# A z tile's sixteen units summed in five bursts of 4, 3, 3, 3 and 3 instead of four bursts of 4

## The diff under test

The sizes of a z tile's bursts become a list. The burst of a unit, its first and last unit, the count that a burst waits for and the burst that frees a slot of `product` are worked out from that list. Over the kernel there are 120 bursts instead of 96. What is summed, and by how many matmuls, stays.

```diff
-BURST = 4
+
+BURST_SIZES = (4, 3, 3, 3, 3)
 ZGROUPS = 64
 ZFULL = 4 * NU // ZGROUPS
...
-BURSTS = NU // BURST
-ZBURSTS = BURSTS // ZFULL
+ZBURSTS = len(BURST_SIZES)
+BURSTS = ZFULL * ZBURSTS
...
+def burst_units(k):
+
+    tile, b = divmod(k, ZBURSTS)
+    first = tile * (ZGROUPS // 4) + sum(BURST_SIZES[:b])
+    return first, first + BURST_SIZES[b]
+
+
+def burst_of(v):
+
+    return next(k for k in range(v // (ZGROUPS // 4) * ZBURSTS, CHUNKS * BURSTS) if v < burst_units(k)[1])
...
-            if u % BURST == BURST - 1:
-                due.append((users + LAG, ("burst", (c * NU + u) // BURST)))
+            k = burst_of(c * NU + u)
+            if c * NU + u + 1 == burst_units(k)[1]:
+                due.append((users + LAG, ("burst", k)))
...
             def stage2(k):
-                pe.wait_ge(product_ready, BURST * (k + 1))
+                first, end = burst_units(k)
+                pe.wait_ge(product_ready, end)
                 if k % ZBURSTS == 0 and k > 0:
                     pe.wait_ge(z_copied, k // ZBURSTS)
-                for i in range(BURST):
-                    pair = BURST * (k % ZBURSTS) + i
+                for v in range(first, end):
+                    pair = v % (ZGROUPS // 4)
                     for n in range(4):
                         ins = pe.matmul(ps_z[32 * n:32 * n + 32, :], selector[:, 30 - 2 * pair:62 - 2 * pair],
-                                        product[:, (BURST * k + i) % PSLOTS, n, :],
+                                        product[:, v % PSLOTS, n, :],
                                         start=(pair == 0), stop=(pair == ZGROUPS // 4 - 1))
                 ins.then_inc(sums_done, 1)
...
                 if v >= PSLOTS:
-                    dve.wait_ge(sums_done, (v - PSLOTS) // BURST + 1)
+                    dve.wait_ge(sums_done, burst_of(v - PSLOTS) + 1)
```

## The computation

```python
e = jnp.stack([tbl_0[ids[:, 0]], ..., tbl_31[ids[:, 31]]], axis=1)   # 2048 x 32 x 64
II, JJ = np.triu_indices(32, k=1)                                    # 496 pairs
z = jnp.sum(e, axis=-1)
outer = jnp.einsum('bpd,pde,bpe->bp', e[:, II, :], kernels, e[:, JJ, :])
h = jnp.concatenate([z, outer, dense_ctx], axis=1)                   # 544 columns
h = jnp.maximum(h @ W_top1 + b_top1, 0.0)
h = jnp.maximum(h @ W_top2 + b_top2, 0.0)
y = h @ W_top3
```

## Where the time went without the edit

| | before |
|---|---|
| time, median of 3 runs (lowest to highest) | 857.51 us (857.47 to 857.61) |
| the profiled execution: its own time / its span | 859.11 us / 857.4 us |
| TensorE matmul busy (PE) | 817.8 us, 95% |
| TensorE weight loads busy (PEld) | 495.3 us, 58% |
| VectorE busy (DVE) | 632.2 us, 74% |
| ScalarE busy (ACT) | 557.3 us, 65% |
| L569, VectorE multiply of one unit, mean of 320 | 1216 ns |
| L581, VectorE multiply of one cross, mean of 128 | 1213 ns |

### Its profile

The page is one execution under the profiler, slowest core; times in us unless marked ns, Lnnn a source line. Parts: engine busy times, 40 slices in busy tenths (PEclk is TensorE's granted clock), DMA queues, the critical chain, the costliest instruction groups (busy, mean ns, idle before and its releaser), DMA issues.

```text
span 857.4 us, 20852 instructions
## 1 busy us (share of the span) xinstructions
PE 817.8 (95%) x7232; PEld 495.3 (58%) x7232; DVE 632.2 (74%) x644; ACT 557.3 (65%) x4221; POOL 484.6 (57%) x518
## 2 busy tenths in 40 slices
PE   0489999999999999999999999999999999999998
PEld 0346566666666655566566655665556666655553
DVE  0358788888898677687788876877778888775550
ACT  0054898787677665577678755776667777764562
POOL 6777777777777547771477736772377745100000
PEclk9789999999999999999999999999999999999999
DMA  2456111111111001110011101110011100000000
GB/s 81 148 175 191 28 28 28 28 28 29 28 29 28 21 15 28 28 29 8 18 28 29 27 16 23 29 27 13 13 26 29 29 19 21 10 2 1 2 1 0
DMA packets 22553, 28.77 MB, mean 34 GB/s; under 512 B 10784, under 2 KB 11568, under 8 KB 22448
## 3 DMA queue, kind: packets, MB, share of 16 engines
q0 software_dynamic: 16384, 16.81, 8.7%
q1 hardware_dynamic: 6032, 10.62, 3.7%
q10 hardware_dynamic: 32, 0.01, 0.0%
HBM read 27.40 MB, written 0.01 MB: 32 GB/s over the span
## 4 chain that ended last, share of the span: by engine, by line
PE 92%; POOL 4%; issue 2%; ACT 1%; DMA 1%; DVE 0%; POOLq 0%; DVEq 0%
PE ps_t L439 42%; PE ps_z L466 21%; PE ps_t L455 13%; PE ps_x L482 7%; PE ps_x L398 4%; PE ps_x L495 3%; POOL x_rows L366 3%; POOL octet L366 2%; PE ps_t L482 2%; PE ps_t L495 1%; ACT cross_product L631 0%; DMA x_rows<-tbl,ids_sb 0%; PE ps_x L406 0%; DMA ids_sb<-ids 0%; PE ps_x L414 0%
## 5 line engine op out<-in xcount | busy, mean ns | idle before, releaser
L631 ACT ACTIVATE cross_product<-cross_product 128x64 f32<-128x64 f32 x2048 | 490.3, 244 | 11.5 <-DVE cross_product L581 7.7
L569 DVE TENSOR_TENSOR product<-ps_t,x_sb 128x1024 f32<-128x1024 f32 x320 | 379.8, 1216 | 153.3 <-PE ps_t L439 153.3
L366 POOL DMA_INDIRECT x_rows<-tbl,ids_sb x384 | 362.8, 945 | 207.9 <-issue 110.3
L439 PE MATMUL ps_t<-x_sb,k_sb 64*128 64x256 f32 x3072 | 390.7, 392 | 2.7 <-DVE cross_product L581 2.0
L631 ACT ACTIVATION_READ_ACCUMULATOR cross_product<-cross_product 128x1 f32 x2048 | 389.7, 190 | 0.0
L439 PEld LDWEIGHTS ps_t<-x_sb,k_sb 64*128 64x128 f32 x3072 | 284.5, 188 | 124.6 <-issue 42.0
L466 PE MATMUL ps_z<-product,selector 128*32 128x256 f32 x3072 | 186.4, 383 | 0.0
L581 DVE TENSOR_TENSOR cross_product<-ps_t,octet 128x1024 f32<-128x1024 f32 x128 | 155.2, 1213 | 6.3 <-PE ps_t L455 4.4
L466 PEld LDWEIGHTS ps_z<-product,selector 128*32 128x32 f32 x3072 | 90.2, 110 | 98.0 <-issue 46.6
L366 POOL DMA_INDIRECT octet<-tbl,ids_sb x128 | 121.1, 946 | 41.0 <-issue 38.4
L455 PE MATMUL ps_t<-kc_sb,x_sb 64*128 64x512 f32 x512 | 136.2, 611 | 0.0
(11 more groups left out here) (38 smaller groups left out, 157.0 us busy)
## 6 DMA issues: line engine op xcount, KB each, us to landing
k_sb<-kg SPq DMA_DIRECT2D x12, 512.0 KB, 4.3
x_rows<-tbl,ids_sb POOLq DMA_INDIRECT x384
octet<-tbl,ids_sb POOLq DMA_INDIRECT x128, 2.4
kc_sb<-kc SPq DMA_DIRECT2D x4, 512.0 KB, 5.6
w_sb<-w SPq DMA_DIRECT2D x1, 1280.0 KB, 10.2
w_sb<-w SPq DMA_DIRECT2D x1, 512.0 KB, 11.0
y<-y_sb ACTq DMA_DIRECT2D x16, 0.5 KB
ids_sb<-ids SPq DMA_DIRECT2D x1, 192.0 KB, 4.9
```

Of the source, the lines that this page charges most:

```text
L366: nc.gpsimd.indirect_dma_start(rows[:, t, f * D:(f + 1) * D], None, tables[4 * q + f], bass.IndirectOffsetOnAxis(ap=ids_sb[:, c // 2, n:n ...
L439: ins = pe.matmul(ps_t[:, bank + side, h * CHUNK:(h + 1) * CHUNK], k_sb[rows, u, h, :], x_row(c, left // 2)[rows, :], start=True, stop=True)
L569: ins = dve.tensor_tensor(product[:, v % PSLOTS, :, :], terms, right.to_broadcast([P, 4, CHUNK]), ALU.mult)
L631: ins = act.activation(terms, terms, ACT.Copy, accum_out=cross_sb[:, s % 2, c % 2 * TILES + t, at:at + 1])
```

## Timing with the edit

Change in run time: -1.2%.

The changed kernel takes 847.84 us (median of 4, 847.70 to 848.53). The ratio to the kernel before is 0.9883, 95% interval 0.9869 to 0.9897: 1.2% faster.

A forecast was written before the change was run, and what follows sets the result against it. TensorE, busy in practically every slice from about 100 us on, was taken to set the end. About 16 us of waiting removed against 6 us added, taken as 9 us net from 857.5: 848.5 us, between 843.5 and 856.

The forecast's parts named there:

- 0.27 us per burst over 96 bursts, 26 us: TensorE's wait for VectorE's products in groups of 5, 5 and 6 users before the change: about 0.27 us per burst, 26 us.
- What stays: Wait left ahead of three of a chunk's fifteen bursts, which follow five or six users: about 24 x 0.27 = 6.5 us.
- perhaps 4: Further wait left where the multiply is split or a turn's reduction holds VectorE: perhaps 4 us more.
- the 16 us foreseen: TensorE's wait for VectorE that the change removes over the kernel: about 16 us.
- The price of a burst: Each of 24 added bursts on TensorE costs 0.22 us for the switches and a few hundredths itself: 6 us.
- The first chunk gains little: The fetching of the first chunk was to gain little; no size was given.
- The rival, that shorter bursts only move the wait: Shorter bursts give VectorE less time to catch up; 24 switches add 6 us to 857.5: 863.5 us; slower had chance 0.13.

## Review

### Why the prediction was right in its sum, and which of its terms were off

**The main cause.** The change takes away a wait of TensorE for VectorE. TensorE makes a user of the three `ps_t` slots (a unit or a cross) in 0.86 us, VectorE multiplies it in 1.22 us. While TensorE runs a burst, the matmuls that sum the finished products of some units, VectorE catches up; then TensorE runs ahead again, and from the fifth user on it finds no free slot in time. Five users between two bursts took 0.17 us too long on average and six 0.41 us; four take 3.65 us, which is 4 x 0.86 + 0.22, with no wait. The change cuts the units ahead of four bursts in five from four to three, so that most of those groups hold four users. With VectorE's multiply of a unit cut to half its columns (0.69 us, less than TensorE's 0.86; half of the pairs' products are left out), the kernel before fell from 857.5 us (859.0 us in the runs beside this one) to 835.2 us and the changed one from 847.8 to only 842.0 us: 22 to 24 us of such waiting before, 6 after. And the change then made the kernel 6.8 us slower, not 9.7 us faster.

The wait in the trace before, in a group of six users that starts at 435.89 us: the second multiply of VectorE, the weight loads of the fifth user and of the sixth, and the sixth user itself.

```profile
438.22 1.21 DVE L581 TENSOR_TENSOR cross_product<-ps_t,octet 128x1024 f32<-128x1024 f32 x1
439.48 0.73 PEld L439 LDWEIGHTS ps_t<-x_sb,k_sb 64*128 64x128 f32 x8 [0.27 <-DVE cross_product L581]
440.61 0.30 PEld L455 LDWEIGHTS ps_t<-kc_sb,x_sb 64*128 64x128 f32 x4 [0.40 <-DVE product L569]
440.62 1.13 PE L455 MATMUL ps_t<-kc_sb,x_sb 64*128 64x512 f32 x4
```

The fifth user was due at 435.89 + 0.97 + 3 x 0.86 = 439.44 us, and its slot came free at 438.22 + 1.21 = 439.43 us. Its matmuls were hardly late, but its weights could not be loaded ahead of time. The sixth, due 0.86 us later at 440.30 us, began at 440.62 us.

**The wait was predicted from which groups it sits in: right, the size somewhat high.** 0.27 us per burst over 96 bursts, 26 us, was foreseen; 22 to 24 us came away with the faster VectorE, 1.6 us of it in the first chunk. From 95 us on the trace before has 58 groups of five users and 30 of six, which gives 58 x 0.17 + 30 x 0.41 = 22.2 us. The forecast took the 0.20 us of the one group of five it had read for all of them, where 30 of the 58 lost only 0.14 us, and counted the groups of the first chunk too.

**What stays was mis-sized.** 6.5 us plus "perhaps 4" for split multiplies and for the reductions were foreseen, about 10 us. Left are 15 groups of five and 8 of six, 15 x 0.18 + 8 x 0.41 = 6 us, and the faster VectorE took 5.9 us from the changed kernel. The 4 us did not come: all 87 groups of four take 3.65 us, with a split multiply or a reduction in them or not. So the wait that went is the 16 us foreseen, because both of its terms were about 4 us too high.

**The price of a burst was set too low.** 0.22 us for two switches between units and a burst and a few hundredths for the burst were foreseen, 6 us for 24 bursts. The switches are as foreseen: the last user before a burst takes 0.96 us and the first one behind a turn 0.97 us, where one among others takes 0.86 us. The Trainium skill says in TensorEngine Tiling (Array Packing), Key Properties, that changing the tiling mode drains TensorE; the 0.10 us at each change between the 64*128 form of the units and another form agree with it. They do not prove it: the sixth user above takes 1.06 us (440.62 to the burst at 441.68) where it takes 0.95 us with the faster VectorE, and no form changes ahead of it; its weight loads had waited for VectorE. So a first weight load that cannot run ahead costs about the same 0.10 us. But bursts of two, three and four units take 1.00, 1.43 and 1.86 us, so a burst has a fixed 0.14 us beside 0.43 us per unit. That makes 24 x 0.36 = 8.6 us; 3.1 us of it is seen directly, as the sum of all bursts rose from 179.4 to 182.5 us.

**"The first chunk gains little" missed about 2.4 us.** One wait of TensorE for a cross product near 88 us fell from 2.0 to 0.6 us, and a part that counts as busy went with it: the six users from 83.07 us on took 9.42 us to their burst, 4.0 us over 6 x 0.86 + 0.22; after the change a burst divides them, and the three and five users around it lose 1.6 us. With the added bursts paid, the 41st user starts 1.9 us earlier. The waits of TensorE by line, before:

```profile
PE ps_x L398 <- DMA octet<-tbl,ids_sb: 23.9, 2, 15.2
PE ps_t L439 <- DVE cross_product L581: 2.0, 1, 2.0
```

and after:

```profile
PE ps_x L412 <- DMA octet<-tbl,ids_sb: 23.9, 2, 15.0
PE ps_t L453 <- DVE cross_product L596: 0.6, 1, 0.6
```

The gathering at the start stays as it was (23.9 us of waiting for the first rows). Together: 22.2 - 6.0 - 8.6 + 2.4 = 10.0 us. The medians differ by 9.7 us and the spans of the two traces by 11.4 us, so the sum lies between them. The size came out this close (848.5 us foreseen, 847.84 measured) by luck as well as by the right mechanism: the errors, two to four microseconds each, went against each other.

**The rival, that shorter bursts only move the wait.** It would have given 863.5 us, and the change gained 9.7 us instead. A kernel with as many bursts, but of 4, 4, 4, 2 and 2 units, did come out there: 862.7 us. It pays for the same 24 bursts, but three groups in five keep five or six users, and a group of two or three saves nothing that one of four had not saved. So it is not the number of bursts that pays, but that nearly all groups fall below the length at which TensorE runs out of slots.

**A wait in the profile that costs nothing.** The weight loads' own waits (engine, tile, line, what they waited for, us, times, longest) before the change:

```profile
PEld ps_t L439 <- DVE product L569: 30.8, 84, 0.7
PEld ps_z L466 <- DVE product L569: 1.5, 3, 0.8
```

and after it:

```profile
PEld ps_t L453 <- DVE product L584: 24.4, 57, 0.7
PEld ps_z L481 <- DVE product L584: 29.5, 53, 0.8
```

Read as losses, the change would have added 28 us at the bursts. All waits of the users' weight loads for VectorE, of which the L439 and L453 lines are the largest, fell from 70.4 to 37.8 us; so read, the change would have gained about 4 us. But a load may overlap the matmuls ahead of it. At most 55 of the 120 bursts after the change have such a wait at their loads, and all 87 groups of four take 3.65 us from their start to the burst, with it or without, and as much with the faster VectorE. So those 29.5 us are loads that could have come earlier and need not, while a wait at the loads of a fifth or sixth user does delay it. Only the starts of the matmuls tell what such a wait costs.

### What to carry to other kernels

Where a faster engine fills a few slots for a slower one and has other work in between, it is the length of a run between two such interruptions that decides whether it waits: find after how many items the wait begins, and cut the runs just below that (here four). The rates alone may put it one item too late: here the second multiply would end 0.97 + 2 x 1.22 = 3.41 us after the start of the run, ahead of the fifth user at 3.55 us, but in the trace it ended after 3.54 us. So the length of each run is best read from start to start. Each further cut costs its fixed price (here 0.36 us) and brings nothing; with the same number of cuts, the nearly equal runs here beat the uneven ones by 15 us. Ask also what the change would be worth if the slower engine were sped up: here it was then a loss of 6.8 us.

### What was not expected of the hardware

A burst on one bank has a fixed cost of 0.14 us (1.00, 1.43 and 1.86 us for two, three and four units, 16, 24 and 32 matmul records), beside the 0.22 us of the units around it. A user whose weight loads had to wait for VectorE takes about 0.10 us longer itself, though its matmuls start at once with the loads (1.06 against 0.95 us).
